# One kernel on one core: the last unit of the key layer moved behind the shared expert's multiplies

### What does this kernel compute?

```python
# 2: key layer: 4 heads, the 8 best of 4096 experts for each token and head
hg = H_all[eidx]                                   # gathered rows
act = gelu(einsum('nhkf,nf->nhk', hg, x_proj)) * probs
acc = einsum('nhk,nhkf->nf', act, hg)
x = x + tanh(g_ffn[0]) * (acc @ Wv / 4)
# 3: attention of layer 1, with relu in place of the softmax
x = x + tanh(g_xattn[1]) * relu_attention(layernorm(x), ctx)
# 4: expert layer 1: a shared expert for all tokens and 2 of 8 routed ones
h = silu(xn @ w_in_shared.T) * (xn @ w_swiglu_shared.T)
x = x + tanh(g_ffn[1]) * (h @ w_out_shared.T + routed(xn))
```

### What was edited?

Only numbers of three of the lists change, and with them the order on three engines. The order on GpSimd and of the DMA queue stays.

```diff
 PE_AT = {
-    ("accT", 0, 3): 12.2, ("keys", 0, 3): 14.8,
+    ("accT", 0, 3): 18.8, ("keys", 0, 3): 20.5,
...
-    ("xT", 0, 0, 0): 26, ("xT", 0, 0, 1): 27,
+    ("xT", 0, 0, 0): 32.2, ("xT", 0, 0, 1): 32.3,
 DVE_AT = {
-    ("dot", 0, 15): 3.5, ("weigh", 0, 15): 7.5,
+    ("dot", 0, 15): 11.2, ("weigh", 0, 15): 14.7,
...
-    ("dot", 1, 0): 15, ("addk", 0, 3): 16, ("stats", 0, 0): 16.5, ("weigh", 1, 0): 19,
+    ("dot", 1, 0): 20.6, ("addk", 0, 3): 21.6, ("stats", 0, 0): 22, ("weigh", 1, 0): 24.5,
...
-    ("normed", 0, 0): 21.5,
+    ("normed", 0, 0): 26.7,
 ACT_AT = {
-    ("gelu", 0, 15): 5, ("accT", 0, 3): 13.1, ("gelu", 1, 0): 16.8,
+    ("gelu", 0, 15): 11.5, ("accT", 0, 3): 20.2, ("gelu", 1, 0): 23.5,
...
-    ("xT", 0, 0, 0): 27, ("xT", 0, 0, 1): 28,
+    ("xT", 0, 0, 0): 33.2, ("xT", 0, 0, 1): 33.4,
```

More of the change, by code:

```diff
@@ L942 @@
 PE_AT = {
-    ("shared", -1, 0): 0, ("shared", -1, 1): 3.5, ("sums", -1, 0): 7, ("shared", -1, 2): 8.7, ("accT", 0, 3): 12.2,
-    ("sums", -1, 1): 13.1, ("keys", 0, 3): 14.8, ("shared", -1, 3): 15.2, ("sums", -1, 2): 18.7, ("rows", -1): 20.4,
-    ("sums", -1, 3): 20.6, ("tile", -1, 0): 22.4, ("xT", 0, 0, 0): 26, ("xT", 0, 0, 1): 27, ("tile", -1, 1): 28,
+    ("shared", -1, 0): 0, ("shared", -1, 1): 3.5, ("sums", -1, 0): 7, ("shared", -1, 2): 8.7, ("accT", 0, 3): 18.8,
+    ("sums", -1, 1): 13.1, ("keys", 0, 3): 20.5, ("shared", -1, 3): 15.2, ("sums", -1, 2): 18.7, ("rows", -1): 20.4,
+    ("sums", -1, 3): 20.6, ("tile", -1, 0): 22.4, ("xT", 0, 0, 0): 32.2, ("xT", 0, 0, 1): 32.3, ("tile", -1, 1): 28,
     ("q", 0, 0): 32.4, ("q", 0, 1): 34, ("score", 0, 0): 36, ("tile", -1, 2): 37.7, ("score", 0, 1): 43.5,
@@ L958 @@
 DVE_AT = {
-    ("dot", 0, 15): 3.5, ("mult", -1, 0): 5.2, ("weigh", 0, 15): 7.5, ("mult", -1, 1): 11, ("mult", -1, 2): 14.6,
-    ("dot", 1, 0): 15, ("addk", 0, 3): 16, ("stats", 0, 0): 16.5, ("weigh", 1, 0): 19, ("mult", -1, 3): 20.5,
-    ("normed", 0, 0): 21.5, ("shared_in", -1): 24, ("results", -2): 25, ("mult", -1, 4): 26.6,
+    ("dot", 0, 15): 11.2, ("mult", -1, 0): 5.2, ("weigh", 0, 15): 14.7, ("mult", -1, 1): 11, ("mult", -1, 2): 14.6,
+    ("dot", 1, 0): 20.6, ("addk", 0, 3): 21.6, ("stats", 0, 0): 22, ("weigh", 1, 0): 24.5, ("mult", -1, 3): 20.5,
+    ("normed", 0, 0): 26.7, ("shared_in", -1): 24, ("results", -2): 25, ("mult", -1, 4): 26.6,
     ("choose", 1, 1, 0): 28, ("choose", 1, 1, 1): 30, ("mult", -1, 5): 32.2, ("choose", 1, 1, 2): 33, ("dot", 1, 1): 36,
@@ L981 @@
 ACT_AT = {
-    ("silu", -1, 0): 2, ("gelu", 0, 15): 5, ("silu", -1, 1): 5.5, ("silu", -1, 2): 10.7, ("accT", 0, 3): 13.1,
-    ("gelu", 1, 0): 16.8, ("silu", -1, 3): 17.2, ("rows", -1, 0): 20.8, ("silu", -1, 4): 24.4, ("rows", -1, 1): 26.5,
-    ("xT", 0, 0, 0): 27, ("xT", 0, 0, 1): 28, ("hidden", -1, 0): 28.8, ("silu", -1, 5): 30.3, ("rows", -1, 2): 32.2,
+    ("silu", -1, 0): 2, ("gelu", 0, 15): 11.5, ("silu", -1, 1): 5.5, ("silu", -1, 2): 10.7, ("accT", 0, 3): 20.2,
+    ("gelu", 1, 0): 23.5, ("silu", -1, 3): 17.2, ("rows", -1, 0): 20.8, ("silu", -1, 4): 24.4, ("rows", -1, 1): 26.5,
+    ("xT", 0, 0, 0): 33.2, ("xT", 0, 0, 1): 33.4, ("hidden", -1, 0): 28.8, ("silu", -1, 5): 30.3, ("rows", -1, 2): 32.2,
     ("q", 0, 0): 34, ("out", -1, 0): 34.5, ("q", 0, 1): 35.7, ("exp", 1, 1): 36.5, ("gelu", 1, 1): 38,
```

### What did one profiled run look like?

The page is one execution under the profiler, slowest core; times in us unless marked ns, Lnnn a source line. Parts: engine busy times, 40 slices in busy tenths (PEclk is TensorE's granted clock), DMA queues, the critical chain, the costliest instruction groups (busy, mean ns, idle before and its releaser), DMA issues. The chain is left out here.

```text
span 4037.5 us, 43398 instructions
## 1 busy us (share of the span) xinstructions
PE 3437.2 (85%) x11808; PEld 1589.1 (39%) x11808; DVE 2515.1 (62%) x6360; ACT 1457.3 (36%) x2134; POOL 2380.3 (59%) x1758
## 2 busy tenths in 40 slices
PE   7999999999999999999753164978897988989897
PEld 2232232323323232232431042545554555545554
DVE  3857848587584866847467466666676675765221
ACT  3434434334333434434221012443434343435132
POOL 5647656475664647656137477767676767677110
PEclk9999999999999999999786577999999998999999
DMA  3001010010101001010249564538453757465211
GB/s 101 21 21 36 13 43 21 27 27 16 43 16 38 21 16 38 16 27 21 90 115 162 109 70 58 106 78 109 74 110 77 109 80 106 79 101 87 61 55 50
DMA packets 145660, 247.18 MB, mean 61 GB/s; under 512 B 32400, under 2 KB 90832, under 8 KB 144080
## 3 DMA queue, kind: packets, MB, share of 16 engines
q0 software_dynamic: 41216, 96.54, 19.4%
q1 hardware_dynamic: 104064, 147.75, 12.4%
q10 hardware_dynamic: 144, 0.00, 0.0%
HBM read 165.79 MB, written 44.83 MB: 52 GB/s over the span
## 5 line engine op out<-in xcount | busy, mean ns | idle before, releaser
L1327 POOL DMA_INDIRECT s_rows<-hidden_table,s_expert_at x1024 | 1037.3, 1013 | 417.1 <-issue 397.0
L496 DVE TENSOR_SCALAR s_probs<-ps_scores 128x1024 f32<-128x1024 f32 x512 | 617.0, 1214 | 428.2 <-PE ps_scores L615 381.5
L375 ACT ACTIVATE s_probs<-s_probs 128x1024 f32<-128x1024 f32 x512 | 541.4, 1057 | 883.6 <-DVE s_probs L496 881.8
L615 PE MATMUL ps_scores<-s_query,s_krope 64*128 64x512 f32 x2048 | 588.3, 653 | 48.3 <-DVE s_probs L496 38.0
L629 PE MATMUL ps_av<-s_probs,s_v 128*64 128x512 f32 x2048 | 556.9, 625 | 1.3 <-ACT s_probs L375 0.5
L280 POOL TENSOR_TENSOR s_pool_prob_sum<-s_pool_prob_sum,s_probs 128x1024 f32<-128x1024 f32 x192 | 453.2, 2360 | 66.0 <-ACT s_probs L375 51.3
L259 POOL TENSOR_TENSOR s_krope<-s_kraw,s_cosT 128x1024 f32<-128x1024 f32 x64 | 150.6, 2352 | 404.6 <-ACT s_kraw L354 404.6
L615 PEld LDWEIGHTS ps_scores<-s_query,s_krope 64*128 64x128 f32 x2048 | 157.3, 187 | 472.6 <-issue 285.1
L1604 DVE CUSTOM_DVE_ANT_0 s_found<-s_rows,s_proj 128x128 f32<-128x128 f32 x1024 | 229.1, 288 | 160.7 <-DMA s_rows<-hidden_table,s_expert_at 141.0
L1770 DVE TENSOR_TENSOR s_hid<-s_hid,s_ps_b 128x512 f32<-128x512 f32 x136 | 93.3, 686 | 325.7 <-PE s_ps_b L1939 280.6
L478 DVE RECIPROCAL s_recip<-s_recip 128x128 f32<-128x128 f32 x256 | 238.4, 939 | 60.4 <-ACT s_recip L352 60.3
(11 more groups left out here) (207 smaller groups left out, 5051.8 us busy)
## 6 DMA issues: line engine op xcount, KB each, us to landing
s_kswap<-s_kraw SPq DMA_DIRECT2D x256, 128.0 KB, 2.3
s_rows<-hidden_table,s_expert_at POOLq DMA_INDIRECT x1024
s_mask_or_rows<-in_maskT SPq DMA_DIRECT2D x64, 256.0 KB, 5.2
s_xs<-expert_slots SPq DMA_DIRECT2D x120, 128.0 KB, 2.5
expert_results<-s_y SPq DMA_DIRECT2D x120, 128.0 KB, 1.9
s_context<-in_ctx POOLq DMA_DIRECT2D x8, 1024.0 KB, 5.2
s_x<-x_after_attention SPq DMA_DIRECT2D x16, 512.0 KB, 8.1
s_ctxT<-in_ctxT SPq DMA_DIRECT2D x16, 512.0 KB, 5.9
```

The source lines that it names most:

```text
L375: nc.scalar.activation(p, p, ACT.Exp, scale=SCALE).then_inc(exp_done, 1)
L496: nc.vector.tensor_scalar(probs[:, i % PROB_SLOTS, :], ps_s[i % SCORE_SLOTS][:], CLIP / SCALE, -CLIP / SCALE, ALU.min, ALU.max).then_inc(c ...
L615: ins = nc.tensor.matmul(ps_s[i % SCORE_SLOTS][:, a * SEQ:(a + 1) * SEQ], krope[head, t % K_SLOTS, kt * P:(kt + 1) * P], query[head, t % 2 ...
L1327: nc.gpsimd.indirect_dma_start(out=rows[:, slot, k, :], out_offset=None, in_=d["table"], in_offset=bass.IndirectOffsetOnAxis(ap=expert_at[ ...
```

### How fast was the old version?

| | |
|---|---|
| median of 3 runs | 4024.9 us |
| the profiled execution, its time | 4039.14 us |
| its span | 4037.5 us |
| busy: PE, DVE, ACT, POOL | 85%, 62%, 36%, 59% of the span |
| window 2913 to 3122 us: PE, DVE, ACT, POOL busy | 179.91, 142.56, 88.11, 150.24 us |

### What happened to the run time?

The kernel needs nearly the same time, 0.42% less.

| | median | runs | lowest to highest |
|---|---|---|---|
| before | 4026.0 us | 13 | 4010.0 to 4036.2 |
| after | 4007.6 us | 13 | 3999.9 to 4018.8 |

The ratio is 0.9958, with a 95% interval of 0.9947 to 0.9969: 14 to 21 us are gone, less than half of the 42 us forecast. The two profiled executions differ by 33.0 us in their spans (4037.5 and 4004.5 us), since each is one draw: the one of the kernel before took 4039.1 us, more than any of its 13 runs, and 4.4 us of the difference lies ahead of the first window, in code that did not change.

The account below looks back on a forecast made before the run. The prediction took dot 15's wait for gathered rows, which idles TensorE at each window's start, as the bound: 7 windows at about 6 us is 42 us, so 4024.9 - 42 = 3983 us, range 3967 to 4003 us.

Parts of the forecast that it names:

- What bounds the window's start: Window start: dot 15's wait for gathered rows holds up multiplies 0 and 1, idling TensorE; 7 waits, 42.6 us in all.
- The gain at q: At q, the attention's first products: start near 2948.5 instead of 2955.17 us, 6 to 7 us earlier in the window.
- The terms given back before q: Before q: results' addition waits for rows gathered back, no earlier than about 2937; transposes add about 1 us of exposed copies.
- The rival of the prediction: GpSimd or late norm becomes the window's clock, late transposes add 1 to 2 us a window: 4035 us; slower, chance 0.03.
- Most of the shift should pass through to the next window.: From q to window's end: GpSimd idles 14 us, no dot waited for rows, so 7 windows keep about 6 us each.

### Why was the prediction wrong?

The prediction was 3983 us, 42 us less than before; 4007.6 us were measured, 18.4 us less. The main cause: the new order brings q, the attention's first products, 37.9 us earlier, summed over seven windows, but about half of that is given back between q and the window's end, because dots there wait for gathered rows that land late beside the bulk loads of the same stretch. Without the mask loads (eight of 256 KB in each window) the same change is worth 32.0 us, from 4010.6 to 3978.6 us, in place of 18.4; with these loads in place but cut to 4 KB each, the changed kernel took 3981.5 us in place of 4007.6.

Point by point:

- What bounds the window's start. The prediction said that dot 15, waiting for its rows at the head of VectorE's list, holds up multiplies 0 and 1 and with them TensorE, for 6.1 us in each of 7 windows. That was right: after the change TensorE does not wait before sums 0 any more, in any window.
- The gain at q, put at 6 to 7 us a window. Right for a full window: over the five full windows (the second to the sixth with a shared expert) q begins on average 47.6 us after the window's begin, where it was 54.2; in the window that the prediction read it gained 7.8 us. The first and seventh gained less, 4.3 and 0.9 us; over all seven the sum is 37.9 us, where 42 was forecast, so 4 of the missing 24 us were never gained.
- The terms given back before q. The results' addition was put at about 36 us after the window's begin (2937) and ran at 35.5 to 36.8; the wait for the transposes' copies was put at 1 us and is 0.8 in every window. Both right, and small. The rival of the prediction, by which GpSimd or the late norm becomes the window's clock and the kernel takes 4035 us, did not come.
- "Most of the shift should pass through to the next window." This is the step that failed. It was argued from 14 us of idle time on GpSimd, and from one window of the kernel before in which no dot behind q waited for rows. In each of the other four full windows of that kernel at least one such dot did wait, the longest for 1.9 to 4.5 us. Of the 14 us, 6.8 come back at the start of every full window in either order and are no reserve. The idle time is room for issuing gathers, not for landing them, and a dot that does not wait shows that its rows came in time, not by how much. In the old order the rows had 6.5 us more; the rows of unit 1, whose dot did not wait in the old order, are waited for 6.81 us in the same window of the new one. The dots of units 1 to 4 wait 2.1 us a window in the old order and 15.8 in the new one; without the mask loads it is 0 and 6.3. Most of that wait stands where VectorE waited for TensorE before, so only a part of it costs time.
- The transfers themselves were not in the sum. SyncE issues 1.75 MB (a store, three masks, half a context) behind the results' addition and behind the load of tile 3's rows, which waits for tile 1. In the window shown the addition came nearly 3 us earlier, tile 1 and with it that load about 10 us (from 47.9 to 37.2 us after the window's begin), and so the burst 10 us, while the gathers of units 1 to 5 kept their time, bound to GpSimd's list. The median landing time of the gathers in that stretch was 6.5 us, and 5.3 us with thin masks; single units took 6.8 and 11.4 us.

The table has the mean over the five full windows, in us from the window's begin, each row from one profiled execution:

| | q | projection of the values, near 117 us | next window |
|---|---|---|---|
| old order | 54.2 | 118.6 | 209.4 |
| new order | 47.6 | 115.9 | 205.5 |
| gain | 6.5 | 2.7 | 3.9 |
| old order, no mask loads | 54.2 | 116.7 | 205.2 |
| new order, no mask loads | 48.3 | 110.9 | 198.9 |
| gain | 5.9 | 5.8 | 6.3 |
| new order, thin masks | 48.6 | 112.1 | 199.7 |

With the masks the gain shrinks between q and the next window from 6.5 to 3.9 us; without them it stays whole. Over the five windows that is 31.6 us, beside the 32.0 us of the medians, and with the masks 19.3 us, beside 18.4. The agreement is closer than single executions warrant. The 118.6 us of the old order hold one window of 125.0. The old order with the store and half the context later, which took as long as the kernel before, has 54.7, 118.1 and 207.9 us in the three columns. Over all windows the two profiled executions with masks differ by 28.6 us, where the medians differ by 18.4. So the table shows where the gain goes, and the size of the loss rests on the medians.

On the mechanism, the Trainium skill, "DMA: Bandwidth & Descriptors", section "Queues, rings and completion order", says that each of the 16 engines takes packets in turn from the queues that have work for it. The traces agree so far as they can. In the window shown, over the 80 us from 30 us after its begin, the gathers' queue moved nearly the same bytes in all three kernels, but its packets took 42.6% of the engines' time in the kernel before, 59.8% in the changed one and 44.5% in that with thin masks (packets, MB, share, in this order):

```profile
q0 software_dynamic: 1889, 4.01, 42.6%
q0 software_dynamic: 1940, 4.12, 59.8%
q0 software_dynamic: 1907, 4.05, 44.5%
```

That is 0.29, 0.39 and 0.30 us a packet, an estimate from these rows. In the 46 us from 34 us after the begin, the two 512 KB loads landed in 9.5 and 9.9 us with the full masks, and in 5.3 and 4.6 us with thin ones. Whether the turns by packet or something behind the engines sets these times, no run here tells apart.

The rival theory was that GpSimd's pace of issue, 1.25 us a gather, is what takes the gain. It falls as the cause, since the issue was the same with and without the bytes of the masks. It may be the next limit, which no run tests: in the window shown GpSimd's long idle times fell from 15.6 us in the changed kernel (6.84, 4.04 and 4.73) to 8.0 us without its mask loads (6.85 and 1.16, in a window of 200.5 us).

What stays open: moving the store and half the context later made the changed kernel 4000.1 us, 7.5 us less, with intervals that touch, and left the kernel before at 4026.3 us; how much of the 29.0 us that the mask loads cost in the new order is due to the first burst and how much to the five later masks was not separated.

### What carries over to other kernels?

When a reordering frees one engine, list what that engine's progress triggers, transfers above all, and see what those transfers will meet; here the earlier start moved a burst of 1.75 MB onto gathers that other engines wait for. Idle time of the issuing engine is not slack in the landing: a dot that does not wait has some reserve, but the trace has to say how much, over all windows. When a shift is lost further on, compare the gain at two or three marks inside the window; where it shrinks is where to look.

### What did the runs show of the hardware?

- What a load costs depends on which transfers it meets and how soon their data are due: the same eight loads of 256 KB a window cost 16.3 us in all in the old order and 29.0 us in the new one.
- In the changed kernel's window shown, the 16 us in which the burst is issued (from 2921.6 us) moved 161 GB/s with the DMA engines 56% busy; in the 16 us behind them, with gathers and the rest of the bulk loads, they were 95% busy and moved 96 GB/s (last two columns):

```profile
2913.40:2929.40 16.00, 12.41 (x40) 6.83 (x40) 12.90 (x44) 3.22 (x7) 12.65 (x14) 0.89 0.56 161
2929.40:2945.40 16.00, 14.39 (x45) 7.90 (x46) 9.20 (x28) 10.21 (x16) 12.52 (x12) 1.00 0.95 96
```

  So a high busy share is not a high rate here. It is read as packets that take longer, not as more bytes; the estimate above, 0.39 us a gather packet in place of 0.29, points the same way.
